# Own rows apart from the others in the latent projections; rotary halves exchanged on ScalarE

**Profiler page.** One profiled execution on the slowest core, in us unless ns is written; L12 is line 12 of the kernel. 1 busy time (PEld: TensorE's weight loads), 2 busy tenths in 40 slices (PEclk: granted clock), 3 DMA queues, 4 the chain that ended last, 5 costly groups with the idle time before them and its releaser, 6 DMA issues.

```text
span 2228.9 us, 57071 instructions; the slowest of 8 cores (2225.4 to 2228.9 us)
## 1 busy us (share of the span) xinstructions
PE 2099.7 (94%) x19528; PEld 1304.0 (59%) x19528; DVE 1188.9 (53%) x2650; ACT 1073.5 (48%) x2007; POOL 253.8 (11%) x1056
## 2 busy tenths in 40 slices
PE   4499999987999999999999999999999999999995
PEld 2166663433777777777777777777644444444552
DVE  0011115556878878878878878878211111114576
ACT  0112223554887887887888888877400000001453
POOL 1000003452101001001001001001001110000000
PEclk8699999996999999999999999999999999999998
DMA  9997888001000000000000000000277776555134
GB/s 156 169 168 126 132 137 147 10 4 23 9 10 12 10 9 12 10 10 12 10 10 12 10 10 12 10 10 12 46 144 134 133 133 132 116 117 96 39 114 151
DMA packets 66481, 145.73 MB, mean 65 GB/s; under 512 B 38432, under 2 KB 42912, under 8 KB 56224
## 3 DMA queue, kind: packets, MB, share of 16 engines
q0 software_dynamic: 17168, 99.76, 27.1%
q1 hardware_dynamic: 49040, 42.31, 6.9%
HBM read 216.63 MB, written 16.78 MB: 105 GB/s over the span
## 4 chain that ended last, share of the span: by engine, by line
PE 91%; DMA 3%; another core or an unknown queue 2%; issue 1%; DVE 1%; POOL 1%; ACT 1%; POOLq 0%; ACTq 0%; DVEq 0%; SPq 0%
PE psE L761 19%; PE pv L625 12%; PE s L604 12%; PE s L570 11%; PE psK L508 6%; PE psO L522 5%; PE wk L551 5%; PE psC L674 5%; PE s L586 5%; PE psZ L793 3%; PE wk L542 3%; PE psY L830 2%; DMA x<-x_r 2%; PE s L600 1%
## 5 line engine op out<-in xcount | busy, mean ns | idle before, releaser
L1166 DVE TENSOR_REDUCE pm<-s 128x1 f32<-128x512 f32 x896 | 614.8, 689 | 182.6 <-PE s L570 172.2
L963 ACT ACTIVATE P<-s 128x512 bf16<-128x512 f32 x1152 | 595.3, 604 | 68.3 <-PE s L604 65.2
L570 PE MATMUL s<-K,Q 128*128 128x512 bf16 x1152 | 442.0, 385 | 11.1 <-DVE pm L1166 5.8
L761 PE MATMUL psE<-wo,Q 128*128 128x512 bf16 x2048 | 444.5, 380 | 4.2 <-SPq L358 3.6
L625 PE MATMUL pv<-Vx,P 128*128 128x129 bf16 x4608 | 357.4, 219 | 0.7 <-POOL P L460 0.6
L761 PEld LDWEIGHTS psE<-wo,Q 128*128 128x128 bf16 x2048 | 200.6, 98 | 246.5 <-issue 7.1
L625 PEld LDWEIGHTS pv<-Vx,P 128*128 128x128 bf16 x4608 | 302.3, 97 | 70.8 <-issue 3.6
L604 PE MATMUL s<-Q,K 128*128 128x128 bf16 (+3 forms) x4608 | 341.7, 215 | 0.0
L604 PEld LDWEIGHTS s<-Q,K 128*128 128x128 bf16 x4608 | 282.1, 98 | 84.2 <-issue 51.3
L1096 DVE TENSOR_TENSOR x<-psE,xres 128x512 bf16<-128x512 f32 x64 | 44.3, 691 | 357.2 <-PE psE L761 357.1
L953 ACT CAST Vx<-wk 128x512 bf16<-128x512 f32 x256 | 153.3, 599 | 145.0 <-PE wk L551 144.8
(11 more groups left out here) (119 smaller groups left out, 1746.3 us busy)
## 6 DMA issues: line engine op xcount, KB each, us to landing
x<-x_r POOLq DMA_DIRECT2D x32, 1024.0 KB, 24.0
wo<-wo_r POOLq DMA_DIRECT2D x32, 1024.0 KB, 10.2
xres<-x_own SPq DMA_DIRECT2D x16, 1024.0 KB, 10.7
out<-x SPq DMA_DIRECT2D x32, 512.0 KB, 3.8
wqa<-wqa_r POOLq DMA_DIRECT2D x4, 2048.0 KB, 78.3
wqb<-wqb_r POOLq DMA_DIRECT2D x4, 2048.0 KB, 23.9
A<-A_r POOLq DMA_DIRECT2D x32, 128.0 KB, 10.4
B<-B_r POOLq DMA_DIRECT2D x4, 1024.0 KB, 18.1
```

What stands on the lines that cost most here:

```text
L570: pe.matmul(v["p"][f"s1_{n % 2}"][:], v["Q"][:, h * 1024 + t * 128:h * 1024 + t * 128 + 128], v["K"][h % 6][:, g * 512:(g + 1) * 512], sta ...
L761: mm = pe.matmul(v["p"][f"psE{t}"][:], v["Q"][:, h * 1024 + t * 128:h * 1024 + t * 128 + 128], v["wo"][k % 3][:, j * 512:(j + 1) * 512], s ...
L963: act.activation(v["P"][n % RING], v["p"][f"s2_{n % STEP}"][:], AF.Exp, scale=SOFTMAX_SCALE).then_inc(s["ex"], 1)
L1166: dve.reduce_max(top, v["p"][f"s1_{n % 2}"][:], axis=AX).then_inc(s["mx"], 1)
```

**Starting point.**

| | before |
|---|---|
| median of 3 runs | 2230.77 us (2230.44 to 2257.97) |
| the profiled execution, its time | 2230.53 us |
| the profiled execution, span of the slowest core | 2228.9 us (all cores 2225.4 to 2228.9) |
| TensorE busy | 2099.7 us, 94% of the span |
| VectorE, ScalarE, GpSimd busy | 53%, 48%, 11% |
| chain that ended last | TensorE 91%, DMA 3%, another core or queue 2% |
| matmuls `psK<-wkva,x` (line 508) | 1024, idle before them 36.0 us, for x |
| matmuls `psO<-wqa,x` (line 522) | 512, idle before them 31.7 us, for wqa |
| GB/s in the first seven of 40 slices | 156 169 168 126 132 137 147 |
| x loads (1024 KB each) | 32, 24.0 us from issue to landing |
| wqa, wkva, cos_k and sin_k, wqb: transfers | 4 of 2048 KB, 4 of 640 KB, 2 of 512 KB, 4 of 2048 KB |
| ScalarE copies of the rotary half, and of the rest (lines 852, 853) | 1.007 us each |
| ScalarE copies of a new key block (lines 944, 945) | 0.58 us each |

**Computes.**

```python
q = rmsnorm(x @ wq_a.T, q_a_ln_w) @ wq_b.T            # 4096 -> 1024 -> 32 heads x 128
q_nope, q_pe = q.reshape(B, S, 32, 128) split at 64
ckv, k_pe = (x @ wkv_a.T) split at 256                # 4096 -> 256 + 64
kv = rmsnorm(ckv, kv_a_ln_w) @ wkv_b.T                # 32 heads x (64 + 128)
k_nope, v = kv.reshape(B, S, 32, 192) split at 64
q_pe = deinterleave(q_pe) * cos + rotate_half(deinterleave(q_pe)) * sin
k_pe = deinterleave(k_pe) * cos + rotate_half(deinterleave(k_pe)) * sin   # one for all heads
out = softmax(causal(q k^T * scale)) @ v @ wo.T
x = layernorm(x + out)
x = layernorm(x + gated_low_rank(x))
```

**Change tried.** x is passed as two arrays, the own rows (`xo_r`) and the other three of every four (`xn_r`). The query latents of the first three own tiles are formed first, chunk by chunk as `wqa` and these rows arrive. Own rows stay in four slots; the others go through a ring of five buffers of 6 KB. The key latents are made in 12 sets of one or three blocks, and three blocks or one own tile at a time alternate among six banks. `xo_r` of tile t is 1 MB on the chip (bfloat16), a quarter of a group of `xn_r` 0.75 MB. ScalarE copies the rotary half in two pieces with the halves exchanged, and the sine table carries the sign; the matmuls into `psRo` and their matrix are gone, and `psC` has three buffers. The last two sets of key latents are turned behind the first two query heads, and the rotary keys are copied into `K` at heads 6 and 8.

```diff
-    p.update(psum(nc, [(f"psK{i}", (128, 512), F32) for i in range(4)]
-                  + [("psO", (128, 1024), F32), ("psX", (128, 1024), BF16), ("psP", (128, 512), BF16)]))
+    p.update(psum(nc, [(f"psO{i}", (128, 1024), F32) for i in range(3)]
+                  + [("psX", (128, 1024), BF16), ("psP", (128, 512), BF16)]))
     p.update(psum(nc, [("psC0", (128, 1024), F32), ("psC1", (128, 1024), F32),
-                       ("psRo", (128, 1024), F32)]))
+                       ("psC2", (128, 1024), F32)]))
...
-FRONT = []
-for _g in range(8):
-    FRONT += [("kv", _g)] + [("tq", _g - 1)] * (_g > 0) + [("own", _g), ("tk", _g)]
-FRONT += [("tq", 7)]
-X_EV = {ph: n + 1 for n, ph in enumerate([ph for ph in FRONT if ph[0] in ("tk", "tq")])}
+SETS = [[(g, 0) for g in range(3)], [(3, 0)]] + [[(g, r) for r in (1, 2, 3)] for g in range(7)]
+SETS += [[(g, 0) for g in (4, 5, 6)], [(7, r) for r in (1, 2, 3)], [(7, 0)]]
+NSETS = len(SETS)
+BLOCKS = [sum(len(b) for b in SETS[:n + 1]) for n in range(NSETS)]
+BANKS = [[0, 1, 2], [3]] + [[0, 1, 2]] * 5 + [[3, 4, 5], [0, 1, 2], [3, 4, 5], [0, 1, 2], [3]]
...
+OWN_AT = [0, 1, 2, 2, 2, 2, 2, 2]
+
+
+def piece(kind, n, *turned):
+
+    return [(kind, n, 0), (kind, n, 1)] + list(turned[:1]) + [(kind, n, 2), (kind, n, 3)] + list(turned[1:])
+
+
+FRONT = [("lock", 0, q) for q in range(8)]
+FRONT += [("kv", 0, 0), ("tq", 0), ("kv", 0, 1), ("tq", 1), ("kv", 0, 2), ("kv", 0, 3), ("tq", 2)]
+FRONT += piece("own", 3, ("tk", 0)) + piece("kv", 1) + piece("kv", 2, ("tq", 3), ("tk", 1))
+for _g in range(4):
+    FRONT += piece("own", 4 + _g, ("tk", 2 + _g)) + piece("kv", 3 + _g, ("tq", 4 + _g))
+for _n in range(7, NSETS - 1):
+    FRONT += piece("kv", _n, ("tk", _n - 1))
+FRONT += piece("kv", NSETS - 1)
+LATE = [("tk", NSETS - 2), ("tk", NSETS - 1)]
+X_EV = {ph: n + 1 for n, ph in enumerate([ph for ph in FRONT + LATE if ph[0] in ("tk", "tq")])}
...
+def bank_users():
+
+    users, seen = {}, {}
+    for kind, n, *q in FRONT:
+        if q and q[0] == 0:
+            mine = BANKS[n] if kind == "kv" else range(6) if kind == "lock" else [2 * OWN_AT[n], 2 * OWN_AT[n] + 1]
+            users[kind, n] = {seen[b] for b in mine if b in seen}
+            for b in mine:
+                seen[b] = ("own", b // 2) if kind == "lock" else (kind, n)
+    return users
+
+
+USERS = bank_users()
...
-def pool_x(pool, d, v, s, g, q):
-
-    pool.dma_start(v["x"][g % 2][:, q * 4096:(q + 1) * 4096],
-                   d["x_r"][g][:, q * 4096:(q + 1) * 4096]).then_inc(s[f"x{g % 2}{q}"], 16)
+def pool_own(pool, d, v, s, t):
+
+    if t >= 4:
+        pool.wait_ge(s["kv_mm"], 2 if t == 7 else 1)
+    pool.dma_start(v["own"][:, t % 4 * 4096:t % 4 * 4096 + 4096], d["xo_r"][t]).then_inc(s[f"own{t}"], 16)
+
+
+def pool_group(pool, d, v, s, g):
+
+    for q in range(4):
+        u = 4 * g + q
+        was, part = divmod(u - XRING, 4)
+        if u >= XRING and part == 3:
+            pool.wait_ge(s["kv_mm"], was + 3)
+        elif u >= XRING:
+            pool.wait_ge(s["x_use"], 3 * was + part + 1)
+        pool.dma_start(v["xg"][u % XRING], d["xn_r"][g][:, q * 3072:(q + 1) * 3072]).then_inc(s[f"xg{u % XRING}"], 16)
...
+    own = v["own"].rearrange("p (t c) -> p t c", t=4)
+    src = d["xo_r"].rearrange("t p c -> p t c")
+    for q in range(8):
+        pool.dma_start(v["wqa"][:, q * 4096:(q + 1) * 4096],
+                       d["wqa_r"][:, q * 4096:(q + 1) * 4096]).then_inc(s[f"wqa{q}"], 16)
+        pool.dma_start(own[:, 0:3, q * 512:(q + 1) * 512],
+                       src[:, 0:3, q * 512:(q + 1) * 512]).then_inc(s[f"oa{q}"], 16)
...
-        pool_x(pool, d, v, s, 0, q)
...
-    for q in range(4):
-        pool.dma_start(v["wqa"][:, q * 8192:(q + 1) * 8192],
-                       d["wqa_r"][:, q * 8192:(q + 1) * 8192]).then_inc(s[f"wqa{q}"], 16)
-    for q in range(4):
-        pool_x(pool, d, v, s, 1, q)
-    for g in range(2, 8):
-        pool.wait_ge(s["ow_mm"], g - 1)
-        for q in range(4):
-            pool_x(pool, d, v, s, g, q)
+    pool_own(pool, d, v, s, 3)
+    for g in range(8):
+        pool_group(pool, d, v, s, g)
+        if g < 4:
+            pool_own(pool, d, v, s, g + 4)
     for i in range(4):
-        pool.wait_ge(s["ow_mm"], 7 if i < 2 else 8)
-        if i == 2:
+        pool.wait_ge(s["kv_mm"], NSETS - 2 if i == 0 else NSETS)
+        if i == 1:
             pool.dma_start(v["cos_o"], d["cos_o"]).then_inc(s["coso"], 16)
             pool.dma_start(v["sin_o"], d["sin_o"]).then_inc(s["coso"], 16)
         pool.dma_start(v["wqb"][i], d["wqb_r"][i]).then_inc(s[f"wqb{i}"], 16)
...
         if n >= 2:
-            pool.wait_ge(s["q_rot"], n - 1)
+            pool.wait_ge(s["q_ready"], n - 1)
         pool.tensor_tensor(v["b_scr"][r], v["pe_scr"][r], v["sin_o"][r],
                            op=ALU.mult).then_inc(s["q_rope"], 1)
...
+def lat_bank(v, n, i):
+
+    b = BANKS[n][i]
+    return v["p"][f"psO{b // 2}"][:, b % 2 * 512:b % 2 * 512 + LATW]
+
...
+def pe_free(pe, s, kind, n):
+
+    for who, m in sorted(USERS[kind, n]):
+        if who == "own":
+            pe.wait_ge(s["qn"], m + 1)
+        else:
+            pe.wait_ge(s["kv_cn"], BLOCKS[m])
+            pe.wait_ge(s["kv_kp"], m + 1)
...
+def pe_lock(pe, v, s, q):
+
+    pe.wait_ge(s[f"wqa{q}"], 16)
+    pe.wait_ge(s[f"oa{q}"], 16)
+    some = range(4 * q, 4 * q + 4)
+    for t, kc in [(t, kc) for t in range(3) for kc in some] if q == 7 else [(t, kc) for kc in some for t in range(3)]:
+        mm = pe_query(pe, v, t, kc)
+        if kc == 31:
+            mm.then_inc(s["ow_mm"], 1)
+
+
+def pe_query(pe, v, t, kc):
+
+    for hh in range(2):
+        mm = pe.matmul(v["p"][f"psO{OWN_AT[t]}"][:, hh * 512:(hh + 1) * 512],
+                       v["own"][:, t % 4 * 4096 + kc * 128:t % 4 * 4096 + kc * 128 + 128],
+                       v["wqa"][:, kc * 1024 + hh * 512:kc * 1024 + hh * 512 + 512],
+                       start=(kc == 0), stop=(kc == 31))
+    return mm
...
+def pe_own(pe, v, s, t, q):
+
+    if q == 0:
+        pe.wait_ge(s[f"own{t}"], 16)
+        pe_free(pe, s, "own", t)
+    for kc in range(8 * q, 8 * q + 8):
+        mm = pe_query(pe, v, t, kc)
+    if q == 3:
+        mm.then_inc(s["ow_mm"], 1)
+
+
+def pe_kv(pe, v, s, n, q):
+
+    if n == 0:
         pe.wait_ge(s[f"wkva{q}"], 16)
-        pe.wait_ge(s[f"x{g % 2}{q}"], 16 * (g // 2 + 1))
-        if q == 0 and g >= 1:
-            pe.wait_ge(s["kv_cn"], 4 * g)
-            pe.wait_ge(s["kv_kp"], g)
-        for kc in range(8 * q, 8 * q + 8):
-            for blk in range(4):
-                mm = pe.matmul(p[f"psK{blk}"][:, 0:LATW], x[:, kc * 512 + blk * 128:kc * 512 + blk * 128 + 128],
-                               v["wkva"][:, kc * LATW:(kc + 1) * LATW], start=(kc == 0), stop=(kc == 31))
-    mm.then_inc(s["kv_mm"], 1)
-
-
-def pe_own(pe, v, s, g):
-
-    for q in range(4):
-        pe.wait_ge(s[f"wqa{q}"], 16)
-        if q == 0 and g >= 1:
-            pe.wait_ge(s["qn"], g)
-        for kc in range(8 * q, 8 * q + 8):
-            for hh in range(2):
-                own = v["x"][g % 2][:, kc * 512:(kc + 1) * 512:4]
-                mm = pe.matmul(v["p"]["psO"][:, hh * 512:(hh + 1) * 512], own,
-                               v["wqa"][:, kc * 1024 + hh * 512:kc * 1024 + hh * 512 + 512],
-                               start=(kc == 0), stop=(kc == 31))
-    mm.then_inc(s["ow_mm"], 1)
+    if q == 0:
+        pe_free(pe, s, "kv", n)
+    u = 4 * SETS[n][0][0] + q
+    if SETS[n][0][1]:
+        pe.wait_ge(s[f"xg{u % XRING}"], 16 * (u // XRING + 1))
+    for kc in range(8 * q, 8 * q + 8):
+        for i, (g, r) in enumerate(SETS[n]):
+            if r:
+                o = kc % 8 * 384 + (r - 1) * 128
+                x = v["xg"][u % XRING][:, o:o + 128]
+            else:
+                o = g % 4 * 4096 + kc * 128
+                x = v["own"][:, o:o + 128]
+            mm = pe.matmul(lat_bank(v, n, i), x, v["wkva"][:, kc * LATW:(kc + 1) * LATW],
+                           start=(kc == 0), stop=(kc == 31))
+    if q == 3:
+        mm.then_inc(s["kv_mm"], 1)
+    elif SETS[n][0][1]:
+        mm.then_inc(s["x_use"], 1)
 
 
...
+def pe_latents(pe, v, s, g):
+
+    p = v["p"]
+    pe.wait_ge(s["kv_cn"], BLOCKS[g])
+    pe.wait_ge(s["kv_kp"], g + 1)
+    pe.wait_ge(s["x_ev"], X_EV["tk", g] - 1)
+    if g >= 1:
+        pe.wait_ge(s["tk_ev"], g)
+    for blk in range(len(SETS[g])):
+        for c in range(2):
+            pe.transpose(p["psX"][:, c * 512 + blk * 128:c * 512 + blk * 128 + 128],
+                         v["cn"][:, blk * 256 + c * 128:blk * 256 + c * 128 + 128], v["idn16"])
+        mm = pe.transpose(p["psP"][:, blk * 128:(blk + 1) * 128],
+                          v["kpd"][:, blk * 128:(blk + 1) * 128], v["idn16"])
+    mm.then_inc(s["tk_mm"], 1)
...
+    pe.wait_ge(s["x_ev"], X_EV["tq", 7])
+    pe.wait_ge(s["kv_cn"], BLOCKS[NSETS - 3])
+    pe.wait_ge(s["kv_kp"], NSETS - 2)
     for n in range(H + 1):
         if n < H:
```

(164 more changed lines are left out.)

38 lines of the change are left out of this document (16 added, 22 removed).

**Outcome.** The edit saved 1.3% of the run time.

| | before | after |
|---|---|---|
| median | 2244.37 us (lowest 2230.44) | 2199.88 us (2199.01 to 2201.72) |
| ratio | | 0.9865, 95% interval 0.985 to 0.9881 |
| span of the profiled execution, slowest core | 2228.9 us | 2197.5 us |
| all cores | 2225.4 to 2228.9 us | 2185.4 to 2197.5 us |
| first head's matmuls begin, that core | 348.3 us | 326.2 us |

The change makes the kernel 1.35% faster, about 30 us, where 65 us were forecast.

What follows compares the result with a forecast made beforehand. Loads were taken to set the pace up to the heads (45.6 MB at 165 GB/s). From 2231 us, 51 for an earlier first head and 16 for faster heads left 2164; small stalls made it 2166, range 2150 to 2186.

Steps and rivals of the forecast that it cites:

- both places of the gain: Before the first head's matmuls, 51 us gained; in the 32 heads behind it, 16 us gained.
- The loads set the pace throughout: Before the heads: 45.6 MB at 165 GB/s, 276 us, plus 6 before the first byte, 282; TensorE trails by about 8.
- More than a third of TensorE's work early, between arrivals: Before the heads: of 252 us of latents and about 10 of turns, more than a third early, between arrivals.
- 6 us before the first byte: Start of the loads: some 6 us, an estimate, added to 276 us of loading to give 282.
- The heads start at 297: First head: first 2.1 MB of wqb start near 280, land near 297; heads start then, not at 348, 51 us gained.
- 0.5 us each, 16 us: The 32 heads: without the exchange into psRo (0.55 us of 4.11), 0.5 us gained each, 16 us.
- ScalarE came near: Later heads, with K and V work: they come near ScalarE's 4.1 us.
- The way to slower: Front: own-row transfers and ring cut loads to 125 GB/s, heads 38 us late, about 2253 us; chance of slower 0.02.

Runs made afterwards that it cites:

- new front alone: The changed kernel with the old query heads put back (psRo, two accumulators, one copy of the rotary half): median 2210.44 us, ratio 0.9912.
- new heads alone: The kernel before with only the new query heads (halves exchanged by ScalarE, three accumulators, no psRo): median 2219.2 us, ratio 0.9948.

**Why the prediction was wrong.**

The direction and both places of the gain were right; the size was not: 1.35% against 2.9% forecast.

**Main cause.** The change gains about 30 us because TensorE, which idled in the first 110 us while data came, now gets more done sooner, and because the exchange of halves has left it. Ahead of the matmuls that make the latents it waited 67.7 us before (36.0 for x and 31.7 for wqa) and waits 45.3 now (40.5 before those on own rows, 4.8 for the other rows). With the new front alone the kernel took 2210.4 us (ratio 0.9912), with the new heads alone 2219.2 (0.9948), and the kernel before 2230.4. In the traces of the slowest cores the first head begins 22.1 us earlier, the heads give 7.5 us, and the rest 1.8, together the 31.4 between the spans. The gain is not 65 us because from 118 us on TensorE is itself the limit of the latents, and it starts that stretch late.

**"The loads set the pace throughout": the step that failed.** From it came 297 us for the first head, against 326.2. In the trace TensorE waits for x only 4.8 us in all behind 118 us, and the loads run at 142 GB/s where they could do 165, because the ring of buffers for x is free again only when TensorE has used it. With some 57 us of loading taken away the heads began only 5 us earlier (mean over the cores 319.6 against 324.6 us). With some 52 us of TensorE's work taken away they began 21 us earlier (303.8), and then TensorE did wait for the loads.

**"More than a third of TensorE's work early, between arrivals": wrong, and the reason for it.** When TensorE could begin on the last piece of wqa, at 85.9 us, seven eighths of the query latents of the first three own tiles (128 own rows each) were done, 36 us of the 252 us of latents, one seventh. Still to come were 5 us of these, 139 us of key latents, 69 of the other own rows' query latents and 9 of turns (the transposes of the latents). At the forecast's own rate (11.5 MB at 165 GB/s and 6 us before the first byte) that piece comes at 76 us, and 76 + 5 + 217 is 298, an estimate: TensorE's limit and the 297 of the loads were equal. A schedule without slack on either side passes every delay on, and the start had 28 us of them: the last piece came 10 us later than 76, its matmuls took 2 us longer at a granted clock of 0.76, and 233.3 us passed behind them for 217 of work. Of these last 16 us, 3.85 were a wait for ScalarE to empty the accumulators of the own rows, 3.42 for VectorE, whose first instruction waits for key tables that came at 107.4 us and that it does not read, 4.8 for x, and the rest short waits and a lower clock (0.86 from 93 us) up to 118 us.

**Why the last piece came at 85.9.** By then the DMA engines had written 13.3 MB (140 GB/s up to 40 us, 168 to 80, 169 behind), at the forecast's rate about the forecast's amount, but the three tiles and wqa are 11.5. Of the 1.8 MB more, 0.2 are constants and at most 0.3 the program's instructions; the rest, 1.3 MB at least, was of transfers issued later. The Trainium skill, DMA: Bandwidth & Descriptors, section "Two DMAs through the same engine are not ordered", says that nothing orders DMAs across the 16 engines. The trace agrees in so far as those 1.3 MB of later transfers were already in; that the small pieces of own rows make it worse was not tried. No run shows the 6 us before the first byte that the sum took: in the trace before, the engines wrote at 13 GB/s in the first 3 us and at 73 in the next 3, which costs 4.4 us against 165.

**"The heads start at 297", as the limit of the loads.** With half of the key latents' matmuls of the other rows left out, the heads began at 298 to 308 us, mean 304. So 297 was near what the loads allow, but some 7 us early.

**Heads, "0.5 us each, 16 us".** The faster pace gave 15.4 us in sum, near the 16, but by two errors that cancel, which is luck: the first sixteen gained 0.66 us each (3.45 from 4.11), the later ones 0.30 (4.25 from 4.55). With ScalarE copying the rotary half once instead of twice the late heads repeated every 3.90 us, so its second copy of 1.00 us is what holds them back, by itself and through GpSimd's product, which starts behind it and for which ScalarE waits 0.67 us in every pair of late heads; the two are not parted. That ScalarE came near was said, but the gain of these heads was still taken as 0.5.

What the forecast of the heads left out were two terms. One is the way into attention, 10.0 us from TensorE's last block of V to the first scores instead of 6.9; the new heads alone have 8.3 there, and the rest comes with the new front, from a cause that stays open. The other is the turns of the last latents between the first heads, 1.7 us. On the slowest core a wait for wkvb of 2.75 us and 1.7 us of lower clock behind it came on top. wkvb is issued last, at the end of the latents, now together with three of the four blocks of wqb instead of two, and landed 56 us after its issue in the middle, where it was 44; and its first use, at the 17th head, comes 61 us behind the start of the first head instead of 71. The wait went away when wkvb was issued earlier, with up to 3.9 us less from first head to first scores, but the total did not show it beyond its interval. These terms would leave 6.2 us on that core; measured are 7.5. The new heads alone, where wkvb is never late, have 13.2 from first head to first scores.

**The way to slower.** Loads at 125 GB/s would have cost 38 us at the front. The ring did slow them to 142 in the middle, but at no cost, as TensorE was the limit there.

**What to carry to other kernels.**

When a change lifts one limit, work out the finish of each engine from the moment it can first run without a break, not from its total: time in which TensorE starves at the start is never made up once it is the limit. If two limits come out equal, expect the sum of the small delays on top, here 28 us. And look at what starts early only because the path ahead of it became shorter: here one weight issued last and one wait written ahead of all work became visible.

**What the runs showed of the hardware.**

VectorE's addition became slower when its second operand moved from PSUM to SBUF. Timeline of VectorE and GpSimd, core 0 of the change:

```profile
338.66 1.22 DVE L1148 TENSOR_TENSOR Q<-a_scr,b_scr 64x1024 bf16<-64x1024 f32 x1
...
340.79 1.23 DVE L1141 TENSOR_TENSOR a_scr<-psC,cos_o_sb 64x1024 f32<-64x1024 f32 x1 [0.91 <-ACT pe_scr L942]
340.82 2.12 POOL L481 TENSOR_TENSOR b_scr<-pe_scr,sin_o_sb 64x1024 bf16<-64x1024 bf16 x1 [2.63 <-ACT pe_scr L942]
342.05 1.97 DVE L1148 TENSOR_TENSOR Q<-a_scr,b_scr 64x1024 bf16<-64x1024 f32 x1
```

The same two in a late head of the kernel before, core 5:

```profile
447.24 2.12 POOL L440 TENSOR_TENSOR b_scr<-pe_scr,sin_o_sb 64x1024 bf16<-64x1024 bf16 x1 [2.43 <-ACT pe_scr L852]
...
448.46 1.21 DVE L1055 TENSOR_TENSOR Q<-a_scr,psRo 64x1024 bf16<-64x1024 f32 x1
```

The addition at 338.66 runs with GpSimd idle and takes 1.22 us. With its second operand in PSUM, in the kernel before, it took 1.21 us even beside GpSimd's product. In the change the next one starts at 342.05, while GpSimd's product runs to 342.94, and takes 1.97: it ends 1.08 us behind GpSimd. VectorE's multiplication at 340.79, with one operand in PSUM, stays at 1.23 beside the same product. The Trainium skill, SBUF — State Buffer, section "Who interferes with whom", says that a VectorE instruction with two SBUF inputs contends with a GpSimd instruction that reads SBUF; the trace agrees, with 0.75 us for this addition. No engine on the path of the heads waited for it, as TensorE was the limit of the early ones and ScalarE with GpSimd's product that of the late ones; behind the last head it lengthened the way out by 0.8 us, an estimate from 457.85 to 461.08 us for two additions that take 1.22 each alone.

ScalarE's copy of 32 partitions took 1.00 us, that of 64 partitions 1.01, with 1024 columns each: splitting this copy by partitions doubled its time.
